# A rotation from copied halves in place of a second projection, and another order of the pieces

**Profile.** The page is one execution under the profiler, slowest core; times in us unless marked ns, Lnnn a source line. Parts: engine busy times, 40 slices in busy tenths (PEclk is TensorE's granted clock), DMA queues, the critical chain, the costliest instruction groups (busy, mean ns, idle before and its releaser), DMA issues. The chain is left out here.

```text
span 3301.3 us, 56260 instructions
## 1 busy us (share of the span) xinstructions
PE 2748.2 (83%) x15450; PEld 1230.6 (37%) x15451; DVE 2116.1 (64%) x5279; ACT 1613.9 (49%) x2817; POOL 679.8 (21%) x861
## 2 busy tenths in 40 slices
PE   5457857789889898899889898899889898897688
PEld 3235522233333333333333333333333333333266
DVE  7882356676667676677667676676667676653245
ACT  3222203455555555555555555555555555564234
POOL 3442221212212121212122121212212121210000
PEclk8778957899999999999999999999999999999689
DMA  0003121212122212212122212212121212200000
GB/s 31 0 0 125 61 70 40 62 52 56 30 66 59 65 36 56 66 48 66 37 66 56 55 47 58 66 47 61 38 70 54 53 43 61 66 18 17 20 19 23
DMA packets 82598, 162.00 MB, mean 49 GB/s; under 512 B 28374, under 2 KB 69170, under 8 KB 76754
## 3 DMA queue, kind: packets, MB, share of 16 engines
q1 hardware_dynamic: 81298, 156.49, 17.1%
q0 software_dynamic: 1024, 2.10, 0.2%
HBM read 119.95 MB, written 36.25 MB: 47 GB/s over the span
## 5 line engine op out<-in xcount | busy, mean ns | idle before, releaser
L1198 ACT ACTIVATE tf_probs<-tf_s_ps 128x512 f32<-128x512 f32 x2016 | 1133.8, 597 | 912.9 <-PE tf_s_ps L1109 814.4
L1285 DVE TENSOR_REDUCE tf_neg_maxM<-tf_m_ps 128x1 f32<-128x512 f32 x1536 | 980.4, 678 | 264.1 <-PE tf_m_ps L1081 263.9
L1109 PE MATMUL tf_s_ps<-tf_q_hat,tf_k_hat 76*128 76x512 bf16 x1536 | 608.7, 400 | 122.0 <-DMA tf_q_hat<-tf_max_partsM 101.6
L1081 PE MATMUL tf_m_ps<-tf_k_hat,tf_q_hat 73*128 73x512 bf16 x1536 | 607.5, 404 | 58.2 <-DVE tf_neg_maxM L1285 30.2
L1293 DVE TENSOR_REDUCE tf_neg_maxC<-tf_m_ps 128x3 f32<-128x480 f32 (+2 forms) x552 | 317.4, 612 | 259.4 <-PE tf_m_ps L1092 259.3
L1135 PE MATMUL tf_o_ps<-tf_probs,tf_v_aug 128*9 128x512 f32 x3072 | 406.3, 601 | 0.0
L1081 PEld LDWEIGHTS tf_m_ps<-tf_k_hat,tf_q_hat 73*128 73x128 bf16 x1536 | 153.0, 100 | 571.9 <-DVE tf_neg_maxM L1285 398.3
L1092 PE MATMUL tf_m_ps<-tf_ck_hat,tf_cq_hat 73*128 73x160 bf16 x1536 | 205.6, 244 | 123.9 <-DMA tf_cq_hat<-tf_cq_rows 101.6
L1109 PEld LDWEIGHTS tf_s_ps<-tf_q_hat,tf_k_hat 76*128 76x128 bf16 x1536 | 154.0, 101 | 292.0 <-ACT tf_probs L1198 116.7
L1092 PEld LDWEIGHTS tf_m_ps<-tf_ck_hat,tf_cq_hat 73*128 73x128 bf16 x1536 | 119.2, 101 | 336.5 <-issue 164.5
L848 POOL TENSOR_TENSOR tf_roped<-tf_own,tf_partner 128x512 f32<-128x512 f32 (+1 forms) x96 | 104.2, 1085 | 528.5 <-DVE tf_partner L1268 528.5
(11 more groups left out here) (339 smaller groups left out, 3565.6 us busy)
## 6 DMA issues: line engine op xcount, KB each, us to landing
tf_q_hat<-tf_q_rows SPq DMA_DIRECT2D x24, 1152.0 KB
tf_k_hat<-tf_k_rows SPq DMA_DIRECT2D x72, 384.0 KB
tf_cq_hat<-tf_cq_rows SPq DMA_DIRECT2D x24, 1152.0 KB
tf_q_rows<-tf_parts_q SPq DMA_DIRECT2D x24, 384.0 KB, 2.6
tf_k_rows<-tf_parts_k SPq DMA_DIRECT2D x24, 384.0 KB, 2.6
tf_cq_rows<-tf_parts_cq SPq DMA_DIRECT2D x24, 384.0 KB, 2.5
tf_ck_hat<-tf_ck_rows SPq DMA_DIRECT2D x72, 120.0 KB
moe_w_in<-in_m_in_dram SPq DMA_DIRECT2D x8, 512.0 KB, 6.7
```

Source lines behind the costliest of these rows:

```text
L1081: mm(m_banks[st.bank_of("M", piece)][:, :], q_hat[b][0:ROWS_MAX, head, q * P:(q + 1) * P], k_hat[b][0:ROWS_MAX, head, :], start=True, stop ...
L1109: last = mm(out[:, :], k_hat[b][0:ROWS_ALL, head, kt * P:(kt + 1) * P], q_hat[b][0:ROWS_ALL, head, :], start=True, stop=True)
L1198: nc.scalar.activation(probs[c % PROBS][:, :], s_banks[st.bank_of("S", piece)][:, :], ACT.Exp)\
L1285: nc.vector.tensor_reduce(neg_max["M"][:, piece[2]:piece[2] + 1], m_banks[st.bank_of("M", piece)][:, :], AX.X, ALU.max, negate=True).then_ ...
```

**Old kernel.**

| what | value |
|---|---|
| median of 3 runs | 3305.27 us (3303.38 to 3306.72) |
| the profiled execution's own time | 3303.06 us |
| its span | 3301.3 us |
| granted TensorE clock, mean | 0.905 |
| PE busy | 2748.2 us (83%) |
| VectorE busy | 2116.1 us (64%) |
| ScalarE busy | 1613.9 us (49%) |
| GpSimd busy | 679.8 us (21%) |
| exponentials L1198 | x2016, 597 ns each |
| sum of the rotated halves on GpSimd, L848 | x96, 1085 ns each |
| rotation products on VectorE, 128x512, L1268 | 683 ns each (window 1500 to 2100 us) |

**Task.**

```python
B, L, D, H, NL = 4, 512, 128, 16, 6         # context length 154
def _rope(x):
    half = HD // 2
    inv = 1.0 / 10000.0 ** (jnp.arange(half, dtype=jnp.float32) / half)
    ang = jnp.arange(L, dtype=jnp.float32)[:, None] * inv
    cos, sin = jnp.cos(ang)[None, :, None, :], jnp.sin(ang)[None, :, None, :]
    x1, x2 = (x[..., :half], x[..., half:])
    return jnp.concatenate([x1 * cos - x2 * sin, x1 * sin + x2 * cos], axis=-1)
for i in range(NL):
    xn = _adaln(x, noise_emb, n1_w[i], n1_b[i])
    q, k, v = jnp.split(xn @ qkv_w[i].T, 3, axis=-1)
    a = _attn(_rope(q), _rope(k), v, src_mask) @ so_w[i].T      # per head
    x = x + a
    xn = _adaln(x, noise_emb, n2_w[i], n2_b[i])
    q, k, v = _rope(xn @ cq_w[i].T), _rope(context @ ck_w[i].T), context @ cv_w[i].T
    x = x + _attn(q, k, v, ctx_mask) @ co_w[i].T
    xn = _adaln(x, noise_emb, n3_w[i], n3_b[i])
    x = x + (gelu(xn @ f1_w[i].T + f1_b[i]) @ f2_w[i].T + f2_b[i])
```

**Patch.** The second projections of q, k, cross q and cross keys and their weights are gone. ScalarE copies the two halves of the projection crosswise from PSUM into `swapped`; VectorE, after that, multiplies the same bank by the cosine into `own`; GpSimd multiplies `swapped` by the sine into `partner` and adds. `own` and `swapped` have two buffers each. The cross values are copied out of PSUM by ScalarE, where VectorE did it. The plan has other slots for nearly all pieces, and sending and reading back of q and k are now pieces of their own.

```diff
--- before.py
+++ after.py
-MAX_SLOTS = ([c for c in range(15) for _ in range(2)] + [15, 15, 18, 19, 20, 21, 23, 25, 26]
-             + [c for c in range(28, 39) for _ in range(2)] + [39, 40, 41])
-CROSS_MAX_SLOTS = [16 + gr * 12 // 23 for gr in range(23)]
+MAX_SLOTS = [
+    0, 0, 1, 2, 2, 3, 3, 4, 4, 4, 6, 6, 8, 8, 8, 8, 9, 9, 9, 10, 10, 10, 11, 11, 12, 12, 14, 15, 15, 16,
+    16, 16, 19, 21, 24, 25, 26, 27, 28, 29, 29, 30, 31, 31, 31, 31, 32, 32, 33, 33, 33, 34, 34, 35, 35, 36,
+    36, 37, 37, 37, 39, 39, 41, 42]
+CROSS_MAX_SLOTS = [
+    16, 16, 17, 17, 17, 17, 17, 17, 18, 18, 18, 19, 20, 20, 21, 22, 23, 23, 23, 23, 24, 25, 26]
+B_SCORE_SLOTS = [
+    0, 1, 1, 1, 2, 2, 3, 4, 4, 4, 4, 4, 5, 6, 7, 8, 8, 8, 8, 9, 10, 10, 11, 11, 11, 11, 11, 11, 12, 12, 14,
+    14, 15, 15, 15, 16, 17, 18, 19, 19, 20, 21, 21, 22, 23, 23, 23, 23, 24, 24, 25, 26, 26, 27, 28, 28, 29,
+    29, 29, 30, 30, 31, 31, 32]
+D_SCORE_SLOTS = [
+    32, 33, 33, 34, 34, 35, 35, 36, 36, 37, 37, 38, 38, 38, 42, 43, 44, 45, 45, 46]
+B_PV_SLOTS = [
+    3, 5, 7, 10, 11, 13, 14, 17, 19, 20, 23, 25, 27, 30, 32, 33]
+B_COPY_SLOTS = [
+    9, 18, 26, 33]
+B_NORM_SLOTS = [
+    18, 23, 35, 37]
+D_PV_SLOTS = [
+    36, 38, 43, 46]
+D_NORM_SLOTS = [
+    42, 44, 46, 47]
 TIMES = {
-    "R": {"read": 39},
-    "C": {"attT": 0, "proj": 1, "ck": 2, "stats": 2, "ckr": 3, "apply": 4, "send_k": 4, "lnT": 5, "q": 7, "qr": 8,
-          "send_q": 8, "weights": 31, "maxT": 28, "cv": 18},
-    "E": {"attT": 9, "proj": 10, "stats": 11, "apply": 13, "lnT": 15, "bias": 16, "up0": 16, "up1": 16, "up2": 17,
-          "up3": 17, "down": 18, "weights": 22},
-    "A": {"weights": 0, "stats": 20, "apply": 22, "lnT": 24, "q": 25, "qr": 27, "k": 30, "kr": 32, "send": 36, "v": 47},
+    "R": {"read_q": 35, "read_k": 38},
+    "C": {"attT": 0, "proj": 1, "stats": 2, "ck": 3, "ckr": 4, "apply": 4, "lnT": 6, "q": 7, "qr": 7, "send_k": 10,
+          "cv": 13, "send_q": 17, "weights": 19, "maxT": 28},
+    "E": {"attT": 8, "proj": 10, "stats": 11, "apply": 11, "bias": 13, "lnT": 14, "up0": 16, "up1": 16, "up2": 17,
+          "up3": 17, "down": 18, "weights": 19},
+    "A": {"weights": 1, "stats": 19, "apply": 24, "lnT": 25, "q": 26, "qr": 28, "k": 29, "kr": 31, "send_q": 33,
+          "send_k": 34, "v": 46},
     "M": {"maxT": 43},
...
+TURNED = {("A", "q"), ("A", "k"), ("C", "q"), ("C", "ck")}
+LA_PIECES = TURNED | {("C", "lnT"), ("E", "lnT"), ("A", "lnT"), ("A", "v"), ("C", "attT"), ("E", "attT"), ("C", "cv"),
              ("E", "up0"), ("E", "up1"), ("E", "up2"), ("E", "up3")}
-LV_PIECES = {("C", "proj"), ("C", "q"), ("C", "qr"), ("C", "ck"), ("C", "ckr"), ("C", "cv"),
-             ("C", "maxT"), ("E", "proj"), ("E", "down"), ("A", "q"), ("A", "qr"), ("A", "k"),
-             ("A", "kr"), ("M", "maxT"), ("B", "norm"), ("D", "norm")}
+LV_PIECES = {("C", "proj"), ("C", "qr"), ("C", "ckr"), ("A", "qr"), ("A", "kr"), ("C", "maxT"), ("E", "proj"),
+             ("E", "down"), ("M", "maxT"), ("B", "norm"), ("D", "norm")}
...
+CHANNELS = {"L": (LA_PIECES | LV_PIECES) - R_PIECES, "LA": LA_PIECES, "LV": LV_PIECES, "S": S_PIECES, "M": M_PIECES,
...
+def read_as(piece):
+
+    return (piece[0], piece[1] + "r", 0) if piece[:2] in TURNED else piece
...
-        own = sb("own", [P, SEQ])
+        own = [sb(f"own{i}", [P, SEQ]) for i in range(2)]
+        swapped = [sb(f"swapped{i}", [P, SEQ]) for i in range(2)]
...
-        w_a = sb("w_a", [P, 5, D])
-        w_c = sb("w_c", [P, 6, D])
+        w_a = sb("w_a", [P, 3, D])
+        w_c = sb("w_c", [P, 4, D])
...
-            def cut(n):
+            def cut(n, table):
 
                 w = width[n]
 
                 def run(st, piece):
                     u = st.unit(piece[0])
                     step, p = rope_steps[n], parts[n]
+                    total, i = st.at("ROPE", piece)
                     wait_l_read(pool, st, piece)
-                    nc.gpsimd.tensor_tensor(roped[:, 0:w], own[:, 0:w], partner[:, 0:w], ALU.add)\
+                    nc.gpsimd.tensor_tensor(partner[:, 0:w], swapped[i % 2][:, 0:w], rope[:, table, 0:w], ALU.mult)\
+                        .then_inc(partner_made, 1)
+                    pool.wait_ge(partner_made, total + 1)
+                    nc.gpsimd.tensor_tensor(roped[:, 0:w], own[i % 2][:, 0:w], partner[:, 0:w], ALU.add)\
                         .then_inc(rope_summed, 1)
-                    pool.wait_ge(rope_summed, st.at("ROPE", piece)[0] + 1)
+                    pool.wait_ge(rope_summed, total + 1)
...
-            def send_self(st, piece):
-                u = st.unit("A")
-                send("q", q_d, u)
-                send("k", k_d, u)
-
-            def read(st, piece):
-                u, b = st.unit("R"), st.batch("R")
+            def send_self_q(st, piece):
+                send("q", q_d, st.unit("A"))
+
+            def send_self_k(st, piece):
+                send("k", k_d, st.unit("A"))
+
+            def rows_free(st):
                 if st.l is None and st.s0 < 0:
                     sp.wait_ge(rows_set, len(ROWS_FIRST) + (0 if st.s0 == -2 else len(ROWS_LATER)))
                     sp.wait_ge(setup_done, CONSTANTS)
 
                 if st.has("B"):
...
-                load_q("q", q_hat[b % 2], q_d, u)
-                load_k("k", k_hat[b % 2], k_d, mask_d[b:b + 1, :], u)
+
+            def read_q(st, piece):
+                rows_free(st)
+                load_q("q", q_hat[st.batch("R") % 2], q_d, st.unit("R"))
+
+            def read_k(st, piece):
+                b = st.batch("R")
+                rows_free(st)
+                load_k("k", k_hat[b % 2], k_d, mask_d[b:b + 1, :], st.unit("R"))
...
-                ("A", "q"): l_job(feature_major(w_a, 0)), ("A", "qr"): l_job(feature_major(w_a, 1)),
-                ("A", "k"): l_job(feature_major(w_a, 2)), ("A", "kr"): l_job(feature_major(w_a, 3)),
-                ("C", "q"): l_job(feature_major(w_c, 1)), ("C", "qr"): l_job(feature_major(w_c, 2)),
-                ("A", "v"): l_job(values), ("C", "ck"): l_job(cross_keys(3)), ("C", "ckr"): l_job(cross_keys(4)),
+                ("A", "q"): l_job(feature_major(w_a, 0)), ("A", "k"): l_job(feature_major(w_a, 1)),
+                ("C", "q"): l_job(feature_major(w_c, 1)),
+                ("A", "v"): l_job(values), ("C", "ck"): l_job(cross_keys(2)),
...
+            def swap_halves(n, w=SEQ):
+                def run(st, piece):
+                    total, i = st.at("ROPE", (piece[0], n, 0))
+                    act.wait_ge(l_ready, st.at("L", piece)[0] + 1)
+                    wait(act, rope_summed, total - 1)
+                    l_ps, out = l_bank(st, piece), swapped[i % 2]
+                    nc.scalar.activation(out[0:64, 0:w], l_ps[64:P, 0:w], ACT.Copy)
+                    nc.scalar.activation(out[64:P, 0:w], l_ps[0:64, 0:w], ACT.Copy).then_inc(l_read["LA"], 1)
+                return run
+
+            def cross_values(st, piece):
+                l_ps = l_bank(st, piece)
+                act.wait_ge(l_ready, st.at("L", piece)[0] + 1)
+                nc.scalar.activation(cv0[:, :, 0:HD], l_ps[:, 0:D].rearrange("p (h d) -> p h d", h=HEADS), ACT.Copy)
+                for j in range(4):
+                    r = slice(32 * j, 32 * j + 32)
+                    last = nc.scalar.activation(
+                        cv1[r, :, 0:HD], l_ps[r, D:2 * D].rearrange("p (g j d) -> p g j d", g=HG, j=4)[:, :, j, :],
+                        ACT.Copy)
+                last.then_inc(l_read["LA"], 1)
...
-            def rope_half(out, table, second, w=SEQ):
+            def own_half(table, w=SEQ):
                 def run(st, piece):
-                    dve.wait_ge(l_ready, st.at("L", piece)[0] + 1)
-                    if not second:
-                        wait(dve, rope_summed, st.at("ROPE", (piece[0], piece[1] + "r", 0))[0])
-                    nc.vector.tensor_tensor(out[:, 0:w], l_bank(st, piece)[:, 0:w], rope[:, table, 0:w], ALU.mult)\
-                        .then_inc(l_read["LV"], 1)
+                    total, i = st.at("ROPE", piece)
+                    product = product_of[piece[:2]]
+                    wait_l_read(dve, st, product)
+                    wait(dve, rope_summed, total - 1)
+                    nc.vector.tensor_tensor(own[i % 2][:, 0:w], l_bank(st, product)[:, 0:w], rope[:, table, 0:w],
+                                            ALU.mult).then_inc(l_read["LV"], 1)
...
-            def cross_values(st, piece):
-                l_ps = l_bank(st, piece)
-                dve.wait_ge(l_ready, st.at("L", piece)[0] + 1)
-                nc.vector.tensor_copy(cv0[:, :, 0:HD], l_ps[:, 0:D].rearrange("p (h d) -> p h d", h=HEADS))
-                for j in range(4):
-                    r = slice(32 * j, 32 * j + 32)
-                    last = nc.vector.tensor_copy(
-                        cv1[r, :, 0:HD], l_ps[r, D:2 * D].rearrange("p (g j d) -> p g j d", g=HG, j=4)[:, :, j, :])
-                last.then_inc(l_read["LV"], 1)
```

(60 more changed lines are left out.)

**Predicted.** It took TensorE, busy 83% of the span, as the bound, the rest of a step being mostly two waits for DMA-written rows. Sum: 3305 - 70 - 65 - 10 + 25 = 3185 us, range 3115 to 3265.

**After the run.** The edit saved 3.6% of the run time.

The changed kernel takes 3192.0 us (median of 4 runs, 3164.7 to 3193.3) against 3306.0 us before: a ratio of 0.9635, 95% interval 0.9583 to 0.9687, so about 3.6% faster, and 7 us above the predicted 3185 us. The fastest run, 3164.7 us, had a mean granted clock of 0.919, the other three 0.910 or 0.911.

What follows compares the result with a forecast made beforehand.

Steps and rivals of the forecast that it cites:

- the wait of the first score: Each transformer step, first score waiting for the row maxima: wait falls from 4.2 to about 1.5 us, worth 65 us.
- The projections are worth 70 us of TensorE time, all of it on the path: TensorE, half the float32 projections removed: 87.6 us by the records, counted as 70 us since records overlap.
- Blocking on ScalarE by the copies takes back 25 us: ScalarE working in order, copies ahead of exponentials with two score banks: adds 25 us to the time.
- The q rows are loaded four slots ahead, so the maxima land earlier: DMA queue: row maxima no longer queue behind the q row load, landing after 4.6 us now, cross ones 2.3 us.
- The wait of the first cross maximum for the cross q rows stays near 4 us a time: Cross attention: chain about 2 us longer but started a slot earlier, with a little more work ahead; wait unchanged.
- A shorter wait gives back some of the half clock: TensorE just behind a DMA wait runs at half clock; a shorter wait returns some 10 us in all.
- The strongest way to the other side: TensorE held up by copies and shared bank, 6 us a step lost against 3 saved: 3375 us; chance of slower 0.09.

**Why the prediction was right, and where its steps were not.**

**The main cause.** The kernel is faster because of the order of the pieces. The order alone, with the second projections kept, takes 3109.2 us against 3305.7 us, 196 us less. It puts more work of TensorE ahead of the points where it needs rows: the waits for the cross q rows fell by 96 us and those for the row maxima by 61 us, and 69 us less were lost at the lower clock (busy time times one less the granted clock). The exchange of halves in place of the projections (with the cross values copied by ScalarE) costs: 83 us on top of the new order (3192.0 against 3109.2 us) and 72 us on top of the old one (3378.1 against 3305.7 us). The forecast time of 3185 us was nearly met, inside the range, but by luck: in its sum four terms were wrong and cancelled. It had too much for the projections and for the wait of the first score, nothing for the wait of the cross maxima, and too little for the copies.

**The projections are worth 70 us of TensorE time, all of it on the path: mis-sized.** The work did go: at full clock TensorE worked 2557 us with the projections and 2491 us without, 66 us less. But with the projections removed, nothing put in their place and the order held, the time fell by 8 us only (3109.2 to 3101.2 us), and the runs of the two kernels overlap. In the two executions that were profiled 35 us became idle time, 30 us of it in waits for VectorE, and 30 us more were lost at the lower clock (mean 0.930 and 0.918; other runs without the projections had up to 0.927). Busy time of records is not time of the path, even on an engine that is busy for 90% of it.

**Blocking on ScalarE by the copies takes back 25 us: mis-sized, by 66 us.** The copies with GpSimd's product cost 91 us (3101.2 us without them, 3192.0 us with them). ScalarE was half idle, and a copy is short, but TensorE has two banks for scores, and every score that finds both taken waits for an exponential. The groups by line of ScalarE in the kernel after:

```profile
L1232 ACT ACTIVATE tf_swapped<-tf_l_ps 64x512 f32<-64x512 f32 (+1 forms) x96 | 49.9, 520 | 83.1 <-PE tf_l_ps L1057 50.8 <-PE tf_l_ps L1070 32.2
L1233 ACT ACTIVATE tf_swapped<-tf_l_ps 64x512 f32<-64x512 f32 (+1 forms) x96 | 49.4, 515 | 1.1
...
L1258 ACT ACT_TABLE_LOAD x24 | 30.8, 1283 | 0.4
L1276 ACT ACT_TABLE_LOAD x24 | 30.8, 1283 | 2.3 <-PE tf_l_ps L1098 1.9
```

That is 99.3 us of copies. Waits for exponentials went from 50.2 us with the projections removed and nothing in their place to 102.9 us with the copies, and those for the maxima from 24.0 to 74.2 us. With the copies cut to 32 columns the former fell to 60.2 us, so the length of the copies makes most of that wait. With the sine product on VectorE the latter fell to 25.1 us, so the product on GpSimd makes that one. But the median time fell by 23 and 8 us only, with runs that overlap those of the changed kernel, as other waits and, with the product on VectorE, the clock took much of it back. How the 91 us divide between the two was not settled, as the two cures were not tried together. VectorE's groups show a further candidate, argued and not tried by itself: its cosine product now stands behind both copies.

```profile
L1331 DVE TENSOR_TENSOR tf_own<-tf_l_ps,tf_rope 128x512 f32<-128x512 f32 (+1 forms) x96 | 56.8, 591 | 78.8 <-ACT tf_swapped L1233 78.7
```

No table load was added: 24 and 24, as before. The Trainium skill says in "ScalarE: Activation LUTs", section "Table sets: the hidden batching unit", that copy is among the cheap functions found in every table set; this trace agrees.

**The q rows are loaded four slots ahead, so the maxima land earlier: wrong for the whole change.** A slot of the plan is not a time. SyncE's list has the load (slot 35) behind the sending of k (slot 34), which waits for GpSimd, and the trace has it 0.7 us behind that sending. It started 12.7 us ahead of the maxima, against 12.6 us before, and they landed after 5.0 us, against 4.9 us. The order did bring the load forward: alone, it had 14.6 us and a landing time of 3.2 us. The other half of the change took that back, since GpSimd's sine product delays the sending of k: with this product on VectorE the load was 14.6 us ahead again and the maxima landed after 3.1 us. With the load moved by one more slot, ahead of that sending, the landing time was 3.6 us and the kernel took 3165.8 us. The wait fell all the same, from 101.6 to 74.2 us, not by the 65 us of the forecast, because of the other reason that the forecast gave: three more score matmuls stand ahead of the first score that waits, so TensorE works 6.50 us in place of 5.16 us between the turn of the maxima and that score, which itself comes 8.6 us behind the turn in both kernels. With the order alone, which has both reasons, the wait fell to 26.6 us (40.4 us with 13.8 us of idle time at the same places for which the profile shows no releaser; in the kernel after these are 3.4 us).

**The wait of the first cross maximum for the cross q rows stays near 4 us a time: wrong.** This is the largest miss. It fell from 101.6 to 4.2 us in all, so 97 us that the sum had at nothing, and to 5.2 us with the order alone. The chain did get longer, by 1.3 us where about 2 us were forecast: from the cross q projection to the sending of its parts it took 8.9 us before (1591.22 to 1600.15 us) and 10.2 us after (1544.16 to 1554.39 us). But before, TensorE stood at the first cross maximum at 1608.45 us, 17.2 us behind that projection, and after at 1566.95 us, 22.8 us behind it. The new order put, among other things, the cross values and two feed-forward products in between, and some 2.4 us of waits for exponentials and VectorE's maxima fall there too. I had put the extra work in that stretch down as "a little", without summing it.

**A shorter wait gives back some of the half clock: right in kind.** The loss at the lower clock fell by 14 us (199 to 185 us), where 10 us were forecast. With the order alone it fell by 69 us. In the kernel after, a wait for the maxima that ended at 1528.6 us had lasted 4.80 us, and the granted clock from 1530 to 1532.5 us was 0.50, the lower of the two levels (1.2 in place of 2.4 GHz). The Trainium skill, in "TensorE: Matmul & The Clock Gate", section "What's actually happening", says that the gate is set by how busy the engine has been recently, so that activity releases the throttle. The drops behind the waits agree with that; a stretch of 15 us at 0.50, in which TensorE was busy throughout by its records (the last section shows it), does not, and there the measurement decides.

**The strongest way to the other side** was 3375 us, if the copies held TensorE up, the longer cross chain added 3 us of wait a step and the first wait stayed. The copies in the old order took 3378.1 us, but only in part by that way: the cross wait grew by 0.5 us a step, and the rest was 1.8 us a step of waits for exponentials, 1.4 us for the maxima and 47 us in all at the lower clock. What kept the whole change from it was the order.

**What to carry to other kernels.**

Where a change has two parts, time each alone, with the other held: here one was worth 196 us and the other cost 83 us, and the sum looked like a success of both. Compare runs and not only medians: several differences here, of 8 to 26 us, lie within the spread of one kernel's runs (3164.7 to 3193.3 us). Work taken off the busiest engine is worth what its waits let through: ask which engine hands it the next buffer, and what the replacement puts in front of that. Moving a transfer in a plan moves it only as far as the piece ahead of it in the same queue allows, and work added on another engine can hold that piece back, so read its start from the trace, against the moment that needs it.

**What the runs showed of the hardware.**

The lower clock can stay while TensorE is busy again. Windows of the kernel after, 5 us each (PE busy first, PEclk third from the end):

```profile
1825.00:1830.00 5.00, 2.94 (x15) 2.22 (x16) 1.29 (x2) 1.68 (x3) 0.00 (x0) 0.85 0.02 4
1830.00:1835.00 5.00, 5.00 (x19) 1.27 (x18) 3.84 (x12) 2.88 (x5) 0.92 (x2) 0.50 0.00 2
1835.00:1840.00 5.00, 5.00 (x19) 1.56 (x11) 3.27 (x8) 2.28 (x5) 1.62 (x4) 0.50 0.00 0
1840.00:1845.00 5.00, 5.00 (x19) 1.64 (x19) 1.51 (x3) 2.41 (x5) 1.45 (x4) 0.50 0.10 25
```

A wait of 2.82 us ended at 1827 us; from 1830 to 1845 us TensorE was then busy without a gap in the records and still had half the clock. In the step that came three before, a longer wait (4.80 us, until 1528.6 us) was followed by a shorter stretch, with the full clock again from 1535 us. Two executions of the same kernel can differ in the mean clock: 3164.7 us at 0.919 and 3192.6 us at 0.911.

A copy on ScalarE is paid by its columns: 64 partitions by 512 took 0.59 us (1591.38 us in the timeline of the kernel after), as long as 128 by 512 in an exponential (0.596 us), and 64 by 32 took 0.19 us. An exchange of two halves of the partitions therefore costs two full instructions. A float32 product of 128 by 512 out of the copied halves took 0.70 us on VectorE and 1.27 us on GpSimd.

A small transfer pays for a large one issued ahead of it. The row maxima are 16 KB a transfer. Behind the loads of the q and k rows (2.3 MB, in the same queue) they landed after 3.2 us when the load of the q rows had been issued 14.6 us ahead of them, 5.0 us at 12.7 us, 5.8 us at 11.8 us and 6.2 us at 11.2 us; the maxima of the cross attention, which meet no such load, landed after 2.3 us.
